# The last sequence by tiles, and GpSimd's wide products on ScalarE and TensorE

## The edit

- The last sequence's hidden values are scaled, rounded, turned, multiplied and stored by tiles, in lists that alternate the two tiles; b5d of sequence 2 stands ahead of them.
- GpSimd loses the gates (now VectorE), the mixed weights (ScalarE), the halved value weights (half an identity instead) and the gated down weights: TensorE multiplies the weights by a diagonal of gates, which ScalarE makes, and ScalarE copies the product out.
- Layer 0's feed-forward norm goes from VectorE to ScalarE, with a shift that GpSimd makes.
- The lists of all engines and the places in PSUM are laid out anew.

```diff
@@ gpsimd
-            def gate_down_weights(l, u): ...
-                g.tensor_tensor(wdT_gated[:, u, :, :], wdT[:, l, :, :], gate_rows[:, u, :].unsqueeze(1).to_broadcast([P, 3, H]), ALU.mult)
-            def halve_values(): ...
-                g.tensor_scalar(fw_val[:, :, :], fw_val[:, :, :], 0.5, None, ALU.mult)
+            def power_f0(u):
...
+                g.tensor_tensor(rstd["f0"][:, at], squares["f0"][:, at], minus_half[:, at], ALU.pow)
+                g.tensor_tensor(shift_f0[:, at], rows_of_seq(negm["f0"], u), rstd["f0"][:, at], ALU.mult)
@@ scalar
+            def b1n(l, u):
+                after(act, s_shift["f0"], u, 2)
+                for t in range(UT):
+                    s.activation(hq[0][:, at, :], rows_of_seq(xa, u)[:, t, :], ACT.Identity, bias=shift_f0[:, at:at + 1],
+                                 scale=rstd["f0"][:, at:at + 1]).then_inc(s_norm["f0"], 1)
+            def gates_on_diagonal(l):
...
+                for u in range(NB):
+                    ins = s.activation(gate_diag[:, u, :], ident, ACT.Copy, scale=mod_cols[:, l, GB, u:u + 1])
+            def gated_down_out(l, c):
...
+                s.activation(wdT_gated[0:rn, :, c, :], bank(f"w_d{c}", l)[0:rn, :].rearrange("p (b h) -> p b h", b=NB), ACT.Copy)
+            def mixed_weights(k):
...
+                s.activation(w_mixed[:, k, 0, :], w_mixed[:, k, 1, :], ACT.Copy, scale=vec[:, 6 + mk:7 + mk])
+                s.activation(w_mixed[:, k, 1, :], w_mixed[:, k, 1, :], ACT.Copy, scale=omix[:, mk:mk + 1])
-            def copy_gates(l): ...
+            def last_magnitude(t): ...
+                s.activation(last_mag(t), hid[1][:, UT + t, :], ACT.Abs, scale=MAGIC)
+            def last_copy(t): ...
+            def last_rows(t): ...
@@ tensor
+            def turn_and_gate_down(l, c):
...
+                t_.matmul(bank(f"w_d{c}", l)[0:rn, :], wraw_d[l][:, r0:r0 + rn], gate_diag.rearrange("p b j -> p (b j)"), start=True, stop=True)
-            def repeat_gates(l): ...
+            def last_turn(t): ...
+            def last_down(t): ...
-            b5d(1, 1)
-            b6x(1, 2)
-            pe.wait_ge(s_hid[1], 7)
-            b6x(1, 3)
-            b5(1, 2)
-            b5(1, 3)
-            b5d(1, 2)
-            b5d(1, 3)
+            b5(1, 2)
+            last_residual(0)
+            b6x(1, 2)
+            b5d(1, 2)
+            last_turn(0)
+            pe.wait_ge(s_x4, 3)
+            last_turn(1)
+            last_down(0)
+            last_down(1)
@@ vector
+            def gates(): ...
-                normalize(f"f{l}", u, (xa, xb)[l], hq[l][:, tiles(u), :])
+                normalize("f1", u, xb, hq[1][:, tiles(u), :])
-            b4(1, 3, 0)
...
-            b4q(1, 2, 2)
-            b4q(1, 3, 0)
-            b4q(1, 3, 1)
-            b4q(1, 3, 2)
+            last_scale(0, 0)
+            last_scale(0, 1)
+            b4q(1, 2, 2)
+            last_scale(0, 2)
+            last_scale(1, 0)
+            last_scale(0, 3)
...
+            last_round(0, 2)
+            last_round(1, 1)
+            last_round(1, 2)
```

More of the change, by code:

```diff
@@ L82 @@
 POOL_SETUP = 7
+LAST = NB - 1
 ABOVE_LOW, RANGE, TWO_DEN = range(3)
@@ L382, in _ @@
                 sp.dma_start(dst, a[src]).then_inc(s_late, 16)
-            for u in range(NB):
+            for u in range(LAST):
                 sp.wait_ge(s_x4, u + 1)
                 sp.dma_start(out_v[u, :, :, :], rows_of_seq(xb, u)).then_inc(s_out, 16)
-            sp.wait_ge(s_out, 16 * NB)
+            for t in range(UT):
+                sp.wait_ge(s_x4, LAST + t + 1)
+                sp.dma_start(out_v[LAST, :, t, :], rows_of_seq(xb, LAST)[:, t, :]).then_inc(s_out, 16)
+            sp.wait_ge(s_out, 16 * (LAST + UT))
         @block.gpsimd
@@ L430, in power_z0 @@
                 power_of_squares("z0", i)
-            def power_f0(i):
-                power_of_spread("f0", i)
+            def power_f0(u):
+                pool.wait_ge(s_squares["f0"], u + 1)
+                before(pool, s_norm["f0"], u, UT, SEQ)
+                at = tiles(u)
+                g.tensor_tensor(rstd["f0"][:, at], squares["f0"][:, at], minus_half[:, at], ALU.pow).then_inc(s_shift["f0"], 1)
+                after(pool, s_mean["f0"], u, 2)
+                after(pool, s_shift["f0"], u, 2, 1)
+                g.tensor_tensor(shift_f0[:, at], rows_of_seq(negm["f0"], u), rstd["f0"][:, at], ALU.mult).then_inc(s_shift["f0"], 1)
             def power_a1(i):
@@ L475, in biases @@
                 g.tensor_scalar(omix[:, :], vec[:, 6:11], -1.0, 1.0, ALU.mult, ALU.add).then_inc(s_prep, 1)
[L478 to L510, removed]
             power_a0(0)
             power_a0(1)
+            mix_difference()
+            biases()
             power_a0(2)
-            biases()
-            gates()
             power_z0(0)
@@ L604, in center_output1 @@
                 s.activation(w_oc[:, :], w_o[:, :], ACT.Identity, bias=row_mean[:, 0:1]).then_inc(s_centered, 1)
+            def b1n(l, u):
+                after(act, s_shift["f0"], u, 2)
+                for t in range(UT):
+                    at = u % SEQ * UT + t
+                    s.activation(hq[0][:, at, :], rows_of_seq(xa, u)[:, t, :], ACT.Identity, bias=shift_f0[:, at:at + 1],
+                                 scale=rstd["f0"][:, at:at + 1]).then_inc(s_norm["f0"], 1)
             def first_modulation():
@@ L630, in weights_out, with halve_identity @@
             def weights_out(l, part):
[L631 to L641, removed]
+                act.wait_ge(s_wT, 5 * l + part + 1)
+                s.activation(wguT[:, l, part, :], bank(("w_g", "w_u")[part], l)[:, 0:I_FF], ACT.Copy).then_inc(s_wcp, 1)
+            def gates_on_diagonal(l):
+                act.wait_ge(s_ident, 16)
+                act.wait_ge(s_gates, 4)
+                if l == 1:
+                    act.wait_ge(s_wT, 5)
+                for u in range(NB):
+                    ins = s.activation(gate_diag[:, u, :], ident, ACT.Copy, scale=mod_cols[:, l, GB, u:u + 1])
+                ins.then_inc(s_diag, 1)
+            def gated_down_out(l, c):
+                act.wait_ge(s_wT, 5 * l + c + 3)
+                if l == 1:
+                    act.wait_ge(s_down[0], NB)
+                rn = KC[c][1]
+                s.activation(wdT_gated[0:rn, :, c, :], bank(f"w_d{c}", l)[0:rn, :].rearrange("p (b h) -> p b h", b=NB), ACT.Copy).then_inc(s_wcp, 1)
+            def mixed_weights(k):
+                act.wait_ge(s_late, 16 * 6)
+                act.wait_ge(s_prep, 2)
+                mk = k if k < 3 else 4
+                s.activation(w_mixed[:, k, 0, :], w_mixed[:, k, 1, :], ACT.Copy, scale=vec[:, 6 + mk:7 + mk]).then_inc(s_mixed, 1)
+                act.wait_ge(s_mixed, 2 * k + 1)
+                s.activation(w_mixed[:, k, 1, :], w_mixed[:, k, 1, :], ACT.Copy, scale=omix[:, mk:mk + 1]).then_inc(s_mixed, 1)
+            def halve_identity():
+                act.wait_ge(s_ident, 16)
+                s.activation(half_ident[:, :], ident, ACT.Copy, scale=0.5).then_inc(s_half, 1)
             def spread_squares(ln, u, rows, spare):
@@ L808, in b5, with last_magnitude, last_copy, last_rows @@
                 s.activation(hidcol[l][0:rn, u % SEQ, 2, :], half(f"f{l}_hc", u)[0:rn, :], ACT.Copy).then_inc(s_hqc[l], 1)
[L811 to L815, removed]
+            def last_magnitude(t):
+                act.wait_ge(s_hn[1], LAST + t + 1)
+                before(act, s_down[1], LAST, 1, SEQ)
+                s.activation(last_mag(t), hid[1][:, UT + t, :], ACT.Abs, scale=MAGIC).then_inc(s_hmag[1], 1)
+            def last_copy(t):
+                act.wait_ge(s_hqT[1], LAST + t + 1)
+                before(act, s_down[1], LAST, 1, SEQ)
+                cols = hidcol[1][:, 1, :, t * P:(t + 1) * P]
+                src = bank("last_h", t)[:, 0:3 * P].rearrange("p (c t) -> p c t", c=3)
+                s.activation(cols[:, 0:2, :], src[:, 0:2, :], ACT.Copy)
+                rn = KC[2][1]
+                s.activation(cols[0:rn, 2, :], src[0:rn, 2, :], ACT.Copy).then_inc(s_hqc[1], 1)
+            def last_rows(t):
+                act.wait_ge(s_down[1], LAST + t + 1)
+                s.activation(rows_of_seq(xb, LAST)[:, t, :], half("last_x", t)[:, 0:P], ACT.Copy).then_inc(s_x4, 1)
             def b6c(l, u):
@@ L934, in _ @@
             a2(0, 0)
+            modulations(0)
+            modulations(1)
             a3(0, 0)
             a3(0, 1)
+            a2(0, 1)
             a3m(0)
@@ L939, in _ @@
             a1(1, 1)
-            modulations(0)
-            modulations(1)
-            a2(0, 1)
+            center_output()
+            a5s(0)
             a2(1, 0)
-            a5s(0)
             a2(1, 1)
             a3(1, 0)
+            weight_magnitudes(0, 1)
             a3(1, 1)
-            center_output()
             a3m(1)
             a5y(0)
+            mixed_weights(0)
+            mixed_weights(1)
             a6s(0)
+            weights_out(0, 0)
+            a6s(1)
```

(308 more changed lines are left out.)

302 lines of the change are left out of this document (136 added, 166 removed), and 11 rows, old and new, of the table BANK.

## The program it belongs to

```python
mod = (silu(c) @ wmod).reshape(B, 6, 1, 128)          # sa, ca, ga, sb, cb, gb
ga, gb = (2*(g >= 0) - 1) * maximum(abs(g), 0.25)      # for g in ga, gb
x = x + ga * attn(layernorm(x) * (1 + ca) + sa)
x = x + gb * ffn(layernorm(x) * (1 + cb) + sb)         # twice, for L0 and L1

def fp4_quant_dequant(x):                              # per block of 16
    scale = maximum(max(abs(xb)) / 6, 1e-12)
    return GRID[searchsorted(MID, abs(xb / scale))] * sign(xb) * scale
def ffn(x):                                            # 128 -> 352 -> 128
    h = silu(fp4_linear(x, w_gate)) * fp4_linear(x, w_up)
    return fp4_linear(h, w_down)
# RWKV: every product takes xn*mix + shifted(xn)*(1 - mix)
#       x += sigmoid(fr) * (square(relu(fk)) @ f_w_value)
```

## Baseline

| | |
|---|---|
| Time, median of 3 runs (lowest to highest) | 219.24 us (217.61 to 219.3) |
| Profiled execution, its own time | 218.62 us |
| its span, slowest core (all cores) | 216.8 us (214.0 to 216.8) |
| busy PE / DVE / ACT / POOL | 166.7 / 179.5 / 137.0 / 53.0 us |

### Profiler output for the unedited kernel

The page is one execution under the profiler, slowest core; times in us unless marked ns, Lnnn a source line. Parts: engine busy times, 40 slices in busy tenths (PEclk is TensorE's granted clock), DMA queues, the critical chain, the costliest instruction groups (busy, mean ns, idle before and its releaser), DMA issues. The chain is left out here.

```text
span 216.8 us, 2918 instructions; the slowest of 8 cores (214.0 to 216.8 us)
## 1 busy us (share of the span) xinstructions
PE 166.7 (77%) x838; PEld 110.8 (51%) x838; DVE 179.5 (83%) x375; ACT 137.0 (63%) x376; POOL 53.0 (24%) x74
## 2 busy tenths in 40 slices
PE   2679868688675478978866989999788998774665
PEld 1333512222244435746644767897665896542464
DVE  2279959989999999999999896869996788999930
ACT  2444942194156518977789898989999777524221
POOL 4303019200030896091312211132111011080000
PEclk9999876976999889999999999999999999999957
DMA  4699000000000000000000000000000000000101
GB/s 88 141 224 282 17 0 0 0 5 0 0 0 0 3 0 0 0 5 0 3 0 0 0 0 3 2 2 0 3 0 0 0 3 2 2 0 0 51 0 48
DMA packets 6978, 4.78 MB, mean 22 GB/s; under 512 B 1201, under 2 KB 6321, under 8 KB 6962
## 3 DMA queue, kind: packets, MB, share of 16 engines
q1 hardware_dynamic: 6962, 4.59, 8.5%
HBM read 4.06 MB, written 0.52 MB: 21 GB/s over the span
## 5 line engine op out<-in xcount | busy, mean ns | idle before, releaser
L1311 PE MATMUL ps<-wguT,hqcol 128*128 128x352 f32 x64 | 21.3, 468 | 2.6 <-ACT hqcol L786 2.4
L1672 DVE SCALAR_TENSOR_TENSOR hid<-hidcol,hid 128x704 f32<-128x704 f32 (+2 forms) x20 | 18.6, 929 | 0.6 <-ACT hidcol L799 0.4
L1827 DVE TENSOR_TENSOR_SCAN state<-beta,outer 128x512 f32<-128x512 f32 x16 | 18.4, 1200 | 0.0
L1337 PE MATMUL ps<-wdT_gated,hidcol 128*128 128x128 f32 (+1 forms) x96 | 14.3, 310 | 4.1 <-ACT hidcol L808 4.1
L1337 PEld LDWEIGHTS ps<-wdT_gated,hidcol 128*128 128x128 f32 (+1 forms) x96 | 13.7, 224 | 5.2 <-issue 5.0
L1311 PEld LDWEIGHTS ps<-wguT,hqcol 128*128 128x128 f32 x64 | 11.3, 190 | 8.3 <-issue 3.8
L420 POOL TENSOR_TENSOR rstd_of_f<-squares_f,minus_half 128x2 f32<-128x2 f32 x8 | 6.0, 747 | 35.6 <-ACT hq L648 35.6
L1213 PE MATMUL ps<-hcol,wv_rep 128*128 128x512 f32 x16 | 10.7, 820 | 1.9 <-DVE outer L1822 1.9
L1205 PE MATMUL ps<-rope,wqk 128*64 128x512 f32 x32 | 10.2, 768 | 0.9 <-DVE rope L1809 0.9
L793 ACT ACTIVATE th<-ps 128x352 f32<-128x352 f32 x16 | 7.2, 465 | 5.4 <-PE ps L1311 3.2
L1320 PE MATMUL ps<-const,hid 128*128 128x128 f32 (+1 forms) x48 | 7.4, 295 | 4.1 <-DVE hid L1673 4.1
(11 more groups left out here) (250 smaller groups left out, 497.2 us busy)
## 6 DMA issues: line engine op xcount, KB each, us to landing
out<-xb SPq DMA_DIRECT2D x4, 128.0 KB, 1.9
state<-in_wmod SPq DMA_DIRECT2D x1, 384.0 KB, 7.9
xa<-in_x SPq DMA_DIRECT2D x2, 128.0 KB, 2.2
outer<-in_wqk SPq DMA_DIRECT2D x1, 256.0 KB, 4.5
ex<-in_w_gate_up SPq DMA_DIRECT2D x2, 128.0 KB, 3.1
xa<-in_x SPq DMA_DIRECT2D x1, 256.0 KB, 6.8
state<-in_wmod SPq DMA_DIRECT2D x1, 256.0 KB, 5.6
hid<-in_w_gate_up SPq DMA_DIRECT2D x2, 128.0 KB, 4.6
```

The lines of the kernel that those rows point to most:

```text
L1311: t_.matmul(bank(f"f{l}_{'gu'[g]}{t}", u)[:, 0:I_FF], hqcol[l][:, toks(u)][:, t * P:(t + 1) * P], wguT[:, l, g, :], start=True, stop=True) ...
L1337: last = t_.matmul(half(f"f{l}_x", u)[:, t * P:(t + 1) * P], hidcol[l][0:rn, u % SEQ, c, t * P:(t + 1) * P], wdT_gated[0:rn, u, c, :], sta ...
L1672: return v.scalar_tensor_tensor(dst, mag, low, dst, ALU.max, (ALU.add, ALU.subtract)[part])
L1827: return v.tensor_tensor_scan(state[:, m, c, :], beta[:, m, :], src, 0.0, ALU.mult, ALU.add)
```

## Measured

Run time went down by 3.3%.

The changed kernel takes 212.73 us (median of 5 runs, 210.6 to 217.18) against 219.24 us: a ratio of 0.9671, 95% interval [0.9606, 0.9736], or 7.2 us less of 219.24. The ratio leaves out the runs in which the cores of one die were held at a lower clock, 217.18 us among them. The profiled execution took 211.56 us, its slowest core spans 209.8 us (before: 218.62 and 216.8). Busy: PE 169.9, DVE 174.8, ACT 146.1, POOL 29.6 us.

The account below looks back on a forecast made before the run. VectorE was to bound the first half and from 180 us to its end, TensorE and ScalarE 130 to 150 us. End 4.5, smaller steps -0.5, wide products 2, middle 1: 7 us, from 219.2 to 212.3 us, range 208 to 217.

Parts of the forecast that it names:

- the stage of the wide products: GpSimd's four wide products at 189.2 to 194.05 us slow VectorE steps; 2.7 us lost there, 2 counted as recovered.
- the middle: VectorE loses eight norms (2.3 us) and takes on gates, GpSimd's work shrinks, ScalarE gains some 8 us: 1 us gained.
- the discount: Of 2.7 us lost beside GpSimd's wide products, only 2 counted as recovered, since VectorE waits 1.4 us soon after.
- The end: Behind VectorE's last step, 9.1 us of transposes, products, copy and store become some 4.6 by tiles: 4.5 us gained.
- the smaller steps: In the last sequence VectorE does fourteen half-size steps for seven, about 0.5 us more.
- The gates that VectorE takes on: In the middle, VectorE's added work for the gates, about 0.7 us.
- The feared slower way: ScalarE's copies and wide diagonal products from 110 to 166 us make waits: about 222 us; slower by over 1%, chance 0.07.

## Review

### Why the time came out where it was forecast

The time forecast was 212.3 us and 212.73 was measured. The total came out in part by luck: the stage of the wide products gave 4.1 us where 2 were forecast, and the middle gave next to nothing where 1 was.

The main cause is the tail behind 176 us, in two stages of about equal size. From the end of layer 1's attention to its last hidden product, 22.45 us became 18.33: GpSimd's wide products no longer run beside VectorE, whose steps with two SBUF operands are 2.9 us shorter. From VectorE's last step to the end, 8.98 us became 5.02 (medians of the cores): the last sequence goes through in tiles, and TensorE does its last products at a granted clock of 1.00 (2.4 GHz) instead of 0.54 (slowest cores).

- GpSimd's four wide products beside the last roundings were said to cost 2.7 us, of which only 2 would come back, because VectorE waits 1.4 us soon after. The mechanism and the cost were right (2.9 us); the discount was not. In the kernel before, from the start of these products at 189.18 us to VectorE's end, VectorE is never idle for more than 0.06 us at a time (core 6). The wait of 1.4 us that stands there is TensorE's, and it waits for VectorE:

```profile
191.64 0.20 PEld L1303 LDWEIGHTS ps<-const,hq 128*128 128x128 f32 x2 [1.41 <-DVE hq L1673]
```

- With four such products put back, into a tile that nobody reads, that stage took 22.79 us, and the whole kernel rose from a ratio of 0.9671 to 0.9822 against the kernel before. The slowed steps are 2.75 us of it. Another 1.6 us are TensorE's clock, which fell to 0.52 behind an idle time of 2.91 us; in the kernel before it was 1.00 there.
- The end was to fall from 9.1 to 4.6 us, less 0.5 for the smaller steps. The sizes were right: 8.98 to 5.02, and 0.3 against it. The reason was only a part of it: the prediction counted products and priced them from rows at the low clock, without a term for the clock. By estimate 2.6 of the 9.1 us were that clock, and the split by tiles gives some 1.5. One term was also misread: the trace lists two records for each product, so the last tile's three products are six records. They took 0.92 us instead of 0.6; at the low clock's 5.07/24 each they would have taken 1.27. The other tile's six records stand behind VectorE's last step too, and run beside ScalarE's copies.
- With the last sequence whole again, and sequence 2's products still early, the kernel took 214.01 us, and its end 8.03 us. Moving those products ahead by itself, in the kernel before, left the time where it was (ratio 1.0004 [0.9948, 1.006]). In its profiled execution a core whose TensorE fell to 1.2 GHz took 9.92 us for the end where another took 6.66.
- The middle was to gain 1 us, since VectorE bounds the first half and loses the eight norms of layer 0's feed-forward net. This step failed. From the first hidden product of layer 0 to the end of layer 1's attention, with four of the norms in it, the time was 91.28 us before and 91.57 after; the part ahead of it, with the other four, went from 84.94 to 84.38, while cores differ there by 5.4. With these norms back on VectorE the kernel took 211.35 us, as good as without. The gates that VectorE takes on last 1.1 us, not 0.7. VectorE's busy time fell by 1.1 us in that stretch, but TensorE's rose by 2.6 and ScalarE's by 1.9. A busy share of 96% in one window of 20 us had been read as a bound for the whole half.
- The feared slower way (ScalarE's added copies between 110 and 166 us) shows at most in those 0.3 us.

Three things stay open. Of the 4.1 us gained between the end of layer 1's attention and the last hidden product, 0.8 is a wait for ScalarE that is gone. The wide products did not make it, as it ends at 181.40 us, before they start, and it stayed away when they were put back; which part of the new lists removed it was not isolated. What keeps TensorE's clock up at the end was not isolated either. And the move of the mixed weights off GpSimd was not tried by itself.

### What to carry to other kernels

When GpSimd and VectorE work side by side, look at VectorE's steps with two SBUF operands in just that window and compare them with the same shape elsewhere; put back only the neighbour's traffic, into a tile that nobody reads, to price it. Then read TensorE's clock and the waits in that run too, since the put-back traffic can cause a loss that the old kernel did not have. A wait that is to swallow a loss must be one of the engine that loses. At the end of a kernel, splitting the last piece shortens the chain behind the last step; price the work there at the clock that it will have, and read a gain that rests on the clock core by core.

### What the hardware showed beyond expectation

The interference goes both ways. In the kernel before, core 6, GpSimd's product of 128x128 that takes 0.62 us elsewhere lasted 5.14 us while VectorE ran four steps of 128x1024 with two SBUF operands, and those steps were not slowed (1.2 us each, as elsewhere):

```profile
72.47 0.62 POOL L458 TENSOR_SCALAR w_mixed<-w_mixed,vec 128x128 f32<-128x128 f32 x1
...
73.88 5.14 POOL L458 TENSOR_SCALAR w_mixed<-w_mixed,vec 128x128 f32<-128x128 f32 x1
```

```profile
73.92 4.62 DVE L1857 TENSOR_TENSOR state<-state,qshare 128x1024 f32<-128x1024 f32 x4
```

So GpSimd's work cost VectorE 2.9 us in the tail and nothing in these four steps, where GpSimd was the one to wait. The Trainium skill, page "SBUF — State Buffer", section "Who interferes with whom", says that the order of issue, not the shape of the operation, decides which of the two blocks. The trace agrees that the loser can be either engine. On the order it does not bear the page out: on core 6 GpSimd's record starts 0.04 us ahead of VectorE's four steps, and yet GpSimd lasted through all of them (the starts that a trace gives for GpSimd are rough).

TensorE's clock at the end differed between cores that run the same list in the same execution: 1.00 on core 0 and 0.50 on core 2, with the twelve last records at 1.58 and 2.90 us.
